# Seven segments for six in a sort by scatter: where the sums are added and where b2 is added to x

### What does this kernel compute?

```python
seg_sum = segment_sum(edge_attr, src, num_segments=12500)
seg_max = segment_max(edge_attr, src, num_segments=12500)
cnt = segment_sum(ones, src, num_segments=12500)
seg_mean = seg_sum / maximum(cnt, 1.0)
seg_max = where(cnt > 0, seg_max, 0.0)
h = concatenate([seg_sum, seg_max, seg_mean, u[batch]], axis=1)   # 97 columns, batch is all 0
return x + relu(h @ W1 + b1) @ W2 + b2
```

### What does the change do?

A seventh segment of 3 chunks with 7 ranks follows the others; segment 2 gets a chunk more, segment 3 one fewer, segment 4 has 8 chunks and 11 ranks for 11 and 13. Six more planes are filled with zeros (one more chunk with fills). In the last segment the seventh rank, which has no partner, goes to TensorE straight from the window; a window is reloaded only after TensorE's sum. The former sums are no longer a product on TensorE but are added by VectorE, and ScalarE copies the sum once instead of twice. b2 is copied to a bank of PSUM and added to x between the folds of segments 3 and 4. The loads of the weights are issued by ScalarE. TensorE multiplies five times 512 columns of zeros ahead of the last segment.

```diff
-SEGMENTS = [(4, 8, 1), (13, 14, 1), (66, 39, 3), (27, 22, 2), (11, 13, 1), (4, 8, 1)]
+SEGMENTS = [(4, 8, 1), (13, 14, 1), (67, 39, 3), (26, 22, 2), (8, 11, 1), (4, 8, 1), (3, 7, 1)]
 FOLD_AT = [7, 20, 95]
...
 FILLS = 6
-FILL_CHUNKS = 17
+FILL_CHUNKS = 18
 PLANES = BASE[1] + FILLS * FILL_CHUNKS
...
     LAG_STORE = 5
-    EARLY_END, MIDDLE_END, LATE_END = 4, 12, 18
+    EARLY_END, MIDDLE_END, LATE_END = 4, 12, 19
     EARLY, MIDDLE, REMAIN = [(z - a) * FILLS for a, z in ((1, EARLY_END), (EARLY_END, MIDDLE_END), (MIDDLE_END, LATE_END))]
...
         passes_ready = sem("passes_ready")
+        bias_moved = sem("bias_moved")
         x_biased = sem("x_biased")
+        sums_added = sem("sums_added")
         sums_taken = sem("sums_taken")
...
-        def run_folds(eng, q, fold, begin_fold=None):
-
-
-            for of in range(FOLDED_EARLY, LAST):
+        def run_folds(eng, q, fold, folds, begin_fold=None):
+
+
+            for of in folds:
                 if begin_fold is not None:
...
-            sp.dma_start(w1_sb[:, :], w1[0:CAT, :]).then_inc(weights_loaded, 16)
-            sp.dma_start(w1_u[:, :], w1[CAT, :].rearrange("(h o) -> h o", o=1)).then_inc(weights_loaded, 16)
-            sp.dma_start(b1_sb[:, :], b1.rearrange("(h o) -> h o", o=1)).then_inc(weights_loaded, 16)
-            sp.dma_start(u_sb[:, :], u[0:1, :].to_broadcast([HID, 1])).then_inc(weights_loaded, 16)
-            sp.dma_start(w2_sb[:, :], w2[:, :]).then_inc(weights_loaded, 16)
-            sp.dma_start(b2_sb[:, :], b2.rearrange("(o n) -> o n", o=1).to_broadcast([P, NODE_OUT]))\
-                .then_inc(weights_loaded, 16)
             sp.wait_ge(const_made, 1)
...
                     sp.wait_ge(win_raised, p * 2 + (f % 2 + 1))
-                    if f < 2:
-                        sp.wait_ge(unit_summed, p * 2 + (f % 2 + 1))
+                    sp.wait_ge(unit_summed, p * 2 + (f % 2 + 1))
                     load_half(sp, LAST, f, 0, f % 2)
...
                 nc.tensor.transpose(most_ps, most_p[:, :], ident_f[:, :]).then_inc(most_turned, 1)
-                run_folds(pe, q, fold)
+                def warm_up():
+                    pe.wait_ge(sum_folded, q * (PAIRS * 2) + (pair_base[LAST] * 2 + 2))
+                    pe.wait_ge(edges_sent[GROUPS - 1], q * (CHUNKS * 16 * GROUP) + CHUNKS * 16 * GROUP)
+                    for _ in range(5):
+                        nc.tensor.matmul(misc_ps[:, :], ident_f[:, :], zeros[:, 0:BANK_COLS], start=True, stop=True)
+
+                run_folds(pe, q, fold, range(FOLDED_EARLY, LAST))
+                warm_up()
                 pe.wait_ge(mlp_prep, q * 4 + 4)
...
                     if f >= 2:
-                        pe.wait_ge(sums_taken, q * HALVES + (f - 1))
-                        pe.wait_ge(means_taken, q * HALVES + (f - 1))
-                    nc.tensor.matmul(last_sums[h], ident_f[:, :],
-                                     run_sum[:, f * SLOTS:(f + 1) * SLOTS, :].rearrange("p b f -> p (b f)"),
-                                     start=True, stop=False)
+                        pe.wait_ge(sums_added, q * HALVES + (f - 1))
                     for r in range(HALF_LAST):
-                        last = nc.tensor.matmul(last_sums[h], ident_f[:, :], paired[:, h, r, :], start=False,
-                                                stop=(r == HALF_LAST - 1))
+                        last = nc.tensor.matmul(last_sums[h], ident_f[:, :], paired[:, h, r, :], start=(r == 0),
+                                                stop=(r == depth[LAST] - HALF_LAST - 1))
+                    for r in range(2 * HALF_LAST, depth[LAST]):
+                        last = nc.tensor.matmul(last_sums[h], ident_f[:, :], win[:, h, r, :], start=False, stop=True)
                     last.then_inc(unit_summed, 1)
...
             end = end_register(act, "act_end")
+            act.dma_start(w1_sb[:, :], w1[0:CAT, :]).then_inc(weights_loaded, 16)
+            act.dma_start(w1_u[:, :], w1[CAT, :].rearrange("(h o) -> h o", o=1)).then_inc(weights_loaded, 16)
+            act.dma_start(b1_sb[:, :], b1.rearrange("(h o) -> h o", o=1)).then_inc(weights_loaded, 16)
+            act.dma_start(u_sb[:, :], u[0:1, :].to_broadcast([HID, 1])).then_inc(weights_loaded, 16)
+            act.dma_start(w2_sb[:, :], w2[:, :]).then_inc(weights_loaded, 16)
+            act.dma_start(b2_sb[:, :], b2.rearrange("(o n) -> o n", o=1).to_broadcast([P, NODE_OUT]))\
+                .then_inc(weights_loaded, 16)
             act.wait_ge(split_done, 3)
...
                 copy_count(q * (TILES + SEGS) + TILES + SEGS)
-                run_folds(act, q, fold, begin_fold)
+                run_folds(act, q, fold, range(FOLDED_EARLY, LAST), begin_fold)
                 act.wait_ge(mlp_prep, q * 4 + 4)
...
                     h = f % 2
-                    act.wait_ge(unit_summed, q * (PAIRS * 2) + (pair_base[LAST] * 2 + f + 3))
+                    act.wait_ge(sums_added, q * HALVES + (f + 1))
                     if f >= 2:
                         act.wait_ge(cat_transposed, q * (2 * HALVES) + (2 * f - 2))
-                    sums = last_sums[h].rearrange("p (b f) -> p b f", f=FEAT)
-                    nc.scalar.activation(run_sum[:, f * SLOTS:(f + 1) * SLOTS, :], sums, ACT.Copy)
-                    nc.scalar.activation(cat[:, h, :, 0:FEAT], sums, ACT.Copy).then_inc(sums_taken, 1)
+                    nc.scalar.activation(cat[:, h, :, 0:FEAT], run_sum[:, f * SLOTS:(f + 1) * SLOTS, :], ACT.Copy)\
+                        .then_inc(sums_taken, 1)
...
                     h, col = f % 2, f * SLOTS
-                    dve.wait_ge(sums_taken, q * HALVES + (f + 1))
+                    sums = run_sum[:, col:col + SLOTS, :]
+                    dve.wait_ge(unit_summed, q * (PAIRS * 2) + (pair_base[LAST] * 2 + f + 3))
+                    nc.vector.tensor_tensor(sums, sums, last_sums[h].rearrange("p (b f) -> p b f", f=FEAT), ALU.add)\
+                        .then_inc(sums_added, 1)
+                    dve.wait_ge(half_peaked, q * HALVES + (f + 1))
                     if f >= 2:
                         dve.wait_ge(cat_transposed, q * (2 * HALVES) + (2 * f - 2))
-                    nc.vector.tensor_tensor(cat[:, h, :, 2 * FEAT:CAT],
-                                            *scaled(last_sums[h].rearrange("p (b f) -> p b f", f=FEAT), per_count, f),
-                                            ALU.mult).then_inc(means_taken, 1)
-                    dve.wait_ge(half_peaked, q * HALVES + (f + 1))
                     nc.vector.tensor_tensor(cat[:, h, :, FEAT:2 * FEAT],
...
                                             ALU.mult).then_inc(peaks_taken, 1)
+                    dve.wait_ge(sums_added, q * HALVES + (f + 1))
+                    nc.vector.tensor_tensor(cat[:, h, :, 2 * FEAT:CAT], *scaled(sums, per_count, f), ALU.mult)\
+                        .then_inc(means_taken, 1)
...
-                run_folds(dve, q, fold)
+                run_folds(dve, q, fold, [FOLDED_EARLY])
                 dve.wait_ge(x_loaded, q * (16 * (len(X_SPANS) + 1)) + 16 * (len(X_SPANS) + 1))
-                dve.wait_ge(edges_sent[GROUPS - 1], q * (CHUNKS * 16 * GROUP) + CHUNKS * 16 * GROUP)
-                nc.vector.tensor_tensor(x_sb[:, :].rearrange("p (b n) -> p b n", n=NODE_OUT),
-                                        x_sb[:, :].rearrange("p (b n) -> p b n", n=NODE_OUT),
-                                        b2_sb[:, :].unsqueeze(1).to_broadcast([P, BLOCKS, NODE_OUT]), ALU.add)\
+                dve.wait_ge(sum_folded, q * (PAIRS * 2) + (pair_base[FOLDED_EARLY + 1] * 2 + 2))
+                nc.vector.tensor_copy(peak_ps[:, 0:NODE_OUT], b2_sb[:, :]).then_inc(bias_moved, 1)
+                dve.wait_ge(bias_moved, q * 2 + 1)
+                x_blocks = x_sb[:, :].rearrange("p (b n) -> p b n", n=NODE_OUT)
+                nc.vector.tensor_tensor(x_blocks, x_blocks,
+                                        peak_ps[:, 0:NODE_OUT].unsqueeze(1).to_broadcast([P, BLOCKS, NODE_OUT]), ALU.add)\
                     .then_inc(x_biased, 1)
                 dve.wait_ge(x_biased, q + 1)
-
+                dve.sem_inc(bias_moved, 1)
+                run_folds(dve, q, fold, range(FOLDED_EARLY + 1, LAST))
                 def add_out(f):
...
                     mask = last_masks[h].rearrange("p (r b) -> p r b", b=SLOTS)
+                    if f == 0:
+                        dve.wait_ge(unit_step, q * STEPS + step_base[LAST])
                     nc.vector.tensor_tensor(mask, left_t[:, LAST, f * SLOTS:(f + 1) * SLOTS].unsqueeze(1)
```

More of the change, by code:

```diff
@@ L92, in build @@
     HALF_LAST = depth[LAST] // 2
-    assert HALF_LAST * 2 == depth[LAST]
     src_view = src.rearrange("(p t) -> p t", p=P)
```

### What does the profiler show before the change?

The page is one execution under the profiler, slowest core; times in us unless marked ns, Lnnn a source line. Parts: engine busy times, 40 slices in busy tenths (PEclk is TensorE's granted clock), DMA queues, the critical chain, the costliest instruction groups (busy, mean ns, idle before and its releaser), DMA issues.

```text
span 4154.2 us, 88652 instructions
## 1 busy us (share of the span) xinstructions
PE 2787.4 (67%) x20072; PEld 2057.3 (50%) x20072; DVE 2505.4 (60%) x10175; ACT 1752.4 (42%) x5717; POOL 3045.1 (73%) x3143
## 2 busy tenths in 40 slices
PE   6576728888888766666666662077888888764267
PEld 4355516655555444444444441066666665564256
DVE  7466728877777533333333331088888887786398
ACT  6343713477777544444444441033444447300003
POOL 5777777777777777777777777777777777777760
PEclk9777958899999755555555555577777889887689
DMA  7999884411111111111111111333333431364354
GB/s 296 341 382 381 329 296 119 120 26 26 26 26 26 27 26 26 27 26 26 26 27 26 26 27 26 75 111 113 113 112 114 116 97 27 106 188 125 103 171 128
DMA packets 501095, 457.55 MB, mean 110 GB/s; under 512 B 154282, under 2 KB 472532, under 8 KB 500692
## 3 DMA queue, kind: packets, MB, share of 16 engines
q1 hardware_dynamic: 227124, 250.46, 18.3%
q10 hardware_dynamic: 173824, 154.15, 11.9%
q0 software_dynamic: 100000, 51.40, 5.5%
HBM read 223.10 MB, written 231.02 MB: 109 GB/s over the span
## 4 chain that ended last, share of the span: by engine, by line
POOL 35%; PE 19%; issue 17%; DMA 11%; DVE 10%; ACT 5%; SPq 2%; POOLq 1%; DVEq 0%; ACTq 0%
POOL sorted_rows L481 35%; PE start_ps L541 7%; ACT start_sb L674 5%; DMA position<-ahead 5%; DMA sorted_rows<-edges,position 5%; DVE peak_ps L873 4%; PE misc_ps L574 4%; DVE raised L856 2%; PE place_ps L547 2%; PE place_ps L549 2%; PE same_ps L515 2%; SPq L360 1%; PE same_ps L518 1%; PE hot_t_ps L502 1%; DVE picked L801 1%
## 5 line engine op out<-in xcount | busy, mean ns | idle before, releaser
L481 POOL DMA_INDIRECT sorted_rows<-edges,position x3125 | 3036.2, 972 | 984.4 <-issue 971.0
L674 ACT ACTIVATE start_sb<-start_ps 98x128 bf16<-98x128 f32 x3125 | 865.8, 277 | 1272.8 <-PE place_ps L549 574.8
L801 DVE CUSTOM_DVE_ANT_0 picked<-place_ps,hot_owner 128x128 bf16<-128x128 f32 x3125 | 884.6, 290 | 726.5 <-PE place_ps L549 652.8
L541 PE MATMUL start_ps<-hot_owner,hot_block 128*98 128x128 bf16 x3125 | 890.9, 285 | 528.1 <-ACT start_sb L674 461.6
L547 PE MATMUL place_ps<-start_sb,lent 98*128 98x128 bf16 x3125 | 793.3, 254 | 555.5 <-DVE rank_f L801 551.0
L541 PEld LDWEIGHTS start_ps<-hot_owner,hot_block 128*98 128x98 bf16 x3125 | 433.5, 139 | 1129.3 <-ACT start_sb L674 1053.2
L574 PE MATMUL misc_ps<-win,ident_f 128*128 128x224 f32 x2688 | 680.8, 416 | 222.8 <-DMA win<-sorted_rows 120.7
L549 PE MATMUL place_ps<-hot_owner,lent 128*128 128x128 bf16 x3125 | 799.3, 256 | 0.0
L574 PEld LDWEIGHTS misc_ps<-win,ident_f 128*128 128x128 f32 x2688 | 601.4, 231 | 262.4 <-issue 123.2
L547 PEld LDWEIGHTS place_ps<-start_sb,lent 98*128 98x128 bf16 x3125 | 387.1, 124 | 609.2 <-DVE rank_f L801 593.3
L518 PE MATMUL same_ps<-lent 98*128 98x128 bf16 x3125 | 631.0, 258 | 0.0
(11 more groups left out here) (85 smaller groups left out, 1611.4 us busy)
## 6 DMA issues: line engine op xcount, KB each, us to landing
sorted_rows<-zeros SPq DMA_DIRECT2D x110, 1568.0 KB, 17.3
win<-sorted_rows ACTq DMA_DIRECT2D x56, 1456.0 KB
edges<-in_edge_attr SPq DMA_DIRECT2D x625, 80.0 KB
sorted_rows<-edges,position POOLq DMA_INDIRECT x3125
win<-sorted_rows ACTq DMA_DIRECT2D x28, 1232.0 KB
win<-sorted_rows ACTq DMA_DIRECT2D x14, 1568.0 KB
win<-sorted_rows ACTq DMA_DIRECT2D x14, 896.0 KB
win<-sorted_rows SPq DMA_DIRECT2D x14, 896.0 KB
```

What stands on the lines that cost most here:

```text
L481: nc.gpsimd.indirect_dma_start(out=rows[:, :], out_offset=bass.IndirectOffsetOnAxis(ap=position[:, t:t + 1], axis=0), in_=edges[:, k, j * ...
L541: nc.tensor.matmul(start_ps[0:BLOCKS, 0:P], hot_block[:, t, :], hot_owner[:, t, :], start=False, stop=False, skip_group_check=True).then_i ...
L674: nc.scalar.activation(start_sb[:, j, :], start_ps[0:BLOCKS, 0:P], ACT.Copy)\
L801: nc.vector.tensor_tensor_reduce(out=picked[:, j, :], in0=place_slot(j), in1=hot_owner[:, t, :], scale=1.0, scalar=0.0, op0=ALU.mult, op1= ...
```

### How fast was the old version?

| what | value |
|---|---|
| time, median of 3 runs (lowest to highest) | 4158.01 us (4153.45 to 4159.03) |
| the profiled execution's own time / its span | 4156.02 us / 4154.2 us |
| busy: TensorE, VectorE, ScalarE, GpSimd | 67%, 60%, 42%, 73% |
| median scatter on GpSimd, and engine time between two | 958 ns, about 300 ns |
| loads of two window halves of 13 ranks (1,456 KB each), segment 4 | 10.48 us for both |
| granted TensorE clock, 4000 to 4050 us / 4050 to 4100 us | 0.77 / 0.97 |
| VectorE busy in 4000 to 4050 / 4050 to 4100 us | 47.8 us / 46.0 us |
| zeros of the fills ready (memset, 0.74 us + 1.40 us) | 2.1 us |
| one half of the last segment, from pair sum to pair sum | 6.83 us |

### What was predicted before the run?

GpSimd's scatters were taken to bound the kernel from 41.4 to 4029.3 us. Start 2.4, turn 1.5 and tail 5 + 2.5 sum to 11.4 us, from 4158.0 to about 4147 us, range 4139 to 4156.

### Faster or slower?

Change in run time: +0.86%.

The changed kernel took 4193.72 us (median of 4 runs, 4186.72 to 4194.83), the kernel before 4158.52 us beside it: ratio 1.0086, 95% interval 1.0074 to 1.0098. It is slower by 35 us, where about 11 us less had been forecast. The profiled execution took 4194.83 us, its span is 4192.7 us.

The account below looks back on a forecast made before the run.

Parts of the forecast that it names:

- The change can act only at two ends: Whole kernel: the number of scatters stays, so only the first scatter's start and the time after the last can change.
- The step of the middle that was written down: Before the last scatter: segment 5's fold, 7 pairs from 3944 us, ends near 4024, just in time.
- The price of a pair: Fold of segment 5 (8 ranks): about 11.3 us for each of 7 pairs, by element counts.
- Start, -2.4 us: Kernel start: with the weights on ScalarE's queue, fills begin about 2.4 us earlier and the scatters end that much earlier.
- Turn to the last segment, -1.5 us: Behind the last scatter: b2's 6.7 us addition moves between two folds, leaving a bare 5 to 6 us load; about -1.5 us.
- Tail, -7.5 us: Last segment: -0.4 us a half, -5 in all, from 7 ranks for 8; -2.5 us from TensorE's raised clock.
- The way to the other side: Last segment's later reloads cost 1 us a half, six more fills lengthen the scatters by 10: 4168 us; slower 0.07.

### Why was the prediction wrong?

It put the time at 4147 us, within 4139 to 4156, and it was 4193.7. The main cause, outright: the last segment starts when the last scatter has landed and every other fold is done, and the folds were done 53 us after the last scatter (4085.4 against 4032.1 us). Behind the placing (the working out of all edges' ranks), VectorE and TensorE had 28 pairs of window halves, loaded from the sorted planes, to fold where they had 21. These pairs form a queue. It started 34 us later, and its pairs took 17 us (11 ranks) and 14 us (8 ranks). Returning only the chunk that segment 2 had got brought the start of the last segment back from 4085.7 to 4038.7 us and the time to 4148.1 us. Giving the sums of a pair's two halves a bank of PSUM (TensorE's output memory) each, so that neither waits for the other to be read, brought it back to 4039.4 us and 4150.2 us. Each is enough, as each ends the queue before the last segment's rows are in, and these then bound it; their effects therefore overlap and can't be added. With the six segments back and all other parts of the change kept the kernel took 4158.3 us, for 4155.9 of the kernel before beside it: the loss is the segmentation's.

Point by point:

- "The change can act only at two ends." This step failed. The middle, from the placing to the last scatter, was taken as free, as VectorE idled 92 us in it. The change used up this room and more. The room lay between segments 3 and 4 only: in the kernel before the last late fold closed at 4031.05, just behind the last scatter (4029.3).
- The step of the middle that was written down also failed: the fold of segment 5 (8 ranks) "ends near 4024, just in time". It ended at 4085. The fold was thought to begin at 3944, when its rows are in. The rows would have been: with the chunk put back they came at 3944.8. But the fold of segment 4 ended only at 3987. The prediction never followed the moved chunk. ScalarE waits, before the fold of segment 2 begins, for all of segment 2's scatters, and the whole placing waits with it. This wait was in the trace at 156.4 us, one chunk of scatters is 31.6, and it grew to 188.0. The kernel before with only the chunk moved took 4160.4 us against 4155.9, so this delay shows only with the seven pairs behind it.
- The price of a pair was mis-sized: 11.3 us for 8 ranks, by VectorE's element counts; by the same count one of 11 ranks has 14.6. Measured were 14.0 and 17. The counts were right as work, as pairs took 11.3 and 14.6 us once each sum had its own bank. What was left out is a loop. TensorE may sum a pair's second half only when VectorE has read the first sum (both lie in one bank); then the half is reloaded, then VectorE raises it (masks out its empty ranks), and only then does it read the next first sum. In this loop VectorE waited 63 us in all for windows. The kernel before showed it already: its pairs of 11 ranks took 14.6 to 15.6 us among the first six and 16.7 to 17.9 behind them. With TensorE given products of zeros in its idle time inside this loop, and every wait kept, the pairs of segment 3 took 15.4 us and the kernel 4158.9: the low clock of the second sum is a large part of the loop's price.
- Start, -2.4 us, from the earlier issue of the fills: nothing came. The fills were issued at 2.31 us for 4.74, and the first scatter still started at 41.4. The chain of waits of before and after has the last fill's data landing at the same time, 13.78 + 26.21 = 40.0 us and 12.84 + 27.08 = 39.9 us:

```profile
13.78 26.21 DMA sorted_rows<-zeros
```

```profile
12.84 27.08 DMA sorted_rows<-zeros
```

  The 2.4 us gained in issuing were not idle on the DMA engines before: from 2 to 5 us these were 91% busy, mostly with the load of the indices. After, that load shared them with the fills and landed 7.9 us after its issue for 6.7. Earlier issue only lengthened the fills' way (median 17.3 to 21.3 us over the kernel's first 45 us). The Trainium skill (Trainium Kernel Development and Optimization, "Key Constraints") says that DMAs issued by SyncE, ScalarE and GpSimd run on the same 16 engines and that issuing from several only saves the issue time. The trace agrees.
- Turn to the last segment, -1.5 us, from the b2 addition moved between two folds: VectorE was thought to wait there anyway. In the changed kernel it did not, and the 6.69 us of the addition only stood in the queue instead. The term could show only where the queue was in time. With the chunk put back the last segment starts 6.9 us after the last scatter's start, for 9.4 before (4029.3 to 4038.72), 2.5 us less, as one would expect with the b2 addition out of the way. But the last scatter itself came 2.6 us later in that run. In profiles with seven segments it started at 4031.9 to 4034.6, with six at 4025.3 to 4029.7. Six more planes are filled in the former; whether this is the cause wasn't tested.
- Tail, -7.5 us: measured -8.4. A half fell by 0.40 us as forecast, 5.6 us over 14 halves where the sum had 5, and the second half's wait is gone, for which 2.5 had been put. That the wait is wholly gone is in part luck. In the changed kernel TensorE's five products of zeros took 4.55 us, at a granted clock of 1.00 from 4085 to 4093; TensorE had come straight from a fold:

```profile
4085.87 4.55 PE L594 MATMUL misc_ps<-zeros,ident_f 128*128 128x512 f32 x10 [0.68 <-DVE run_sum L921]
```

  With a bank for each sum, TensorE had idled 16.56 us before them, which is the case that the prediction had in mind:

```profile
4034.47 6.17 PE L595 MATMUL misc_ps<-zeros,ident_f 128*128 128x512 f32 x10 [16.56 <-DMA sorted_rows<-edges,position]
```

  There VectorE still waited 2.05 us for TensorE in the second half, with a granted clock of 0.66 from 4046 to 4054, and that half took 8.15 us. From the first pair sum to the end that run took 108.0 us, for 107.0 in the changed kernel and 115.5 before. Less the 5.6 us of the halves that leaves 1.9 us at most for the products behind an idle TensorE.
- The way to the other side was that windows are reloaded too late in the last segment and that the fills lengthen the scatters by 10 us. Neither came: VectorE waited for no window there, and the last scatter started 2.8 us later.

What stays open: why TensorE's second sum kept running at 4.43 or about 6 us when the chunk was put back alone, and at 6.65 in the changed kernel. The loop has a quick and a slow course, the kernel before shows both in one fold, and what decides between them wasn't found. So how the 46 us that the returned chunk gave back divide is only argued: about 32 to 34 for the earlier start of the queue, the rest for its quick pairs.

### What carries over to other kernels?

Idle time of an engine off the critical path is a queue's room. Before adding work to it, write down when the queue starts, what each item costs as measured from item to item (not as busy time), and when it must be empty; then look for every wait that the change lengthens upstream, even by one item. A double buffer whose two halves share a lock (here a PSUM bank guarded by one counter) isn't double: look for the loop in which compute, reload and compute follow one another. And a queue that starts at the right time can still be full at its end: look at when its last item is done, too.

### What did the runs show of the hardware?

In the loop of the late folds, 17.3 us long, TensorE idled 5.34 us before its second sum, and the same 22 products took 6.65 us there and 4.43 us after 0.9 us of idle time. Full speed is 2.4 GHz, and the granted clock of the stretch, 0.81, is a mean of that and 1.2 GHz. Three products of zeros in the gap brought it to 0.94 and the kernel 35 us down, to 4158.9 us, though TensorE is far from being the bottleneck (it was busy 143 of 220 us). The Trainium skill (TensorE: Matmul & The Clock Gate, "What's actually happening") puts it as "the default state is throttled, and activity releases the throttle"; the two clocks above agree with it.

Here a slow sum cost time only inside the loop. With a PSUM bank for each of the two sums the granted clock was 0.86 over 3640 to 3800 us, two sums took 10.3 to 11.5 us together, and the pairs still took VectorE's own 14.6 us.

Making DMA issues earlier by 2.4 us moved the landing of eight fills of 1,568 KB by 0.1 us, since the engines were already busy: 91% of 2 to 5 us before, and 99% or more of 10 to 40 us in both kernels.
